# Attention kernel: scores, diagonal blocks and turned maxima share one ring of three PSUM banks, drained by ScalarE alone

**Trace summary.** The page is one execution under the profiler, slowest core; times in us unless marked ns, Lnnn a source line. Parts: engine busy times, 40 slices in busy tenths (PEclk is TensorE's granted clock), DMA queues, the critical chain, the costliest instruction groups (busy, mean ns, idle before and its releaser), DMA issues. The chain is left out here.

```text
span 2626.4 us, 40901 instructions
## 1 busy us (share of the span) xinstructions
PE 2451.9 (93%) x12710; PEld 1034.0 (39%) x12710; DVE 2078.3 (79%) x3876; ACT 1840.8 (70%) x3608; POOL 1290.8 (49%) x1107
## 2 busy tenths in 40 slices
PE   5878759999999999999999999999886999999998
PEld 3333312333333333333333333333223666666665
DVE  5988878888888888888888888888755787888875
ACT  3666605888888888888888888888743555555554
POOL 3656642535435344353453543534314677777774
PEclk9677757999999999999999999999986999999999
DMA  4777884756647557466474564755302112212110
GB/s 151 240 249 246 266 162 133 149 117 138 142 97 159 120 122 159 98 142 138 110 163 105 137 143 98 162 117 113 88 25 66 51 57 57 57 55 57 57 45 18
DMA packets 273769, 315.54 MB, mean 120 GB/s; under 512 B 38032, under 2 KB 182160, under 8 KB 273424
## 3 DMA queue, kind: packets, MB, share of 16 engines
q1 hardware_dynamic: 264336, 304.54, 48.1%
q10 hardware_dynamic: 9216, 8.39, 0.9%
HBM read 225.78 MB, written 85.46 MB: 119 GB/s over the span
## 5 line engine op out<-in xcount | busy, mean ns | idle before, releaser
L897 DVE CUSTOM_DVE_ANT_0 unread<-max_ps,toeplitz_sb 128x1024 bf16<-128x1024 f32 x1024 | 1219.6, 1222 | 263.8 <-PE max_ps L732 260.0
L844 ACT ACTIVATE probs<-score_ps 128x512 f32<-128x512 f32 (+1 forms) x2048 | 1074.5, 589 | 207.7 <-PE score_ps L761 122.2
L732 PE MATMUL max_ps<-k_low,q_low 96*128 96x512 bf16 x2048 | 719.7, 393 | 27.4 <-DVE ident_bf L888 17.9
L696 POOL TENSOR_TENSOR diag<-diag,diag_decay 128x512 f32<-128x512 f32 x240 | 305.1, 1271 | 840.6 <-ACT diag L852 828.0
L789 PE MATMUL pv_ps<-probs,v 128*32 128x512 f32 x4096 | 546.9, 606 | 0.0
L756 PE MATMUL score_ps<-q_up,k_up 99*128 99x512 bf16 (+3 forms) x1280 | 411.1, 322 | 14.3 <-ACT probs L844 13.4
L761 PE MATMUL score_ps<-q_low,k_low 99*128 99x512 bf16 (+3 forms) x1280 | 406.6, 319 | 6.1 <-ACT probs L844 5.0
L705 POOL TENSOR_TENSOR diag<-diag,shift 128x512 f32<-128x512 f32 x256 | 334.1, 1305 | 86.0 <-DVE diag L931 66.1
L1335 PE MATMUL gu_ps<-wgu_t,turned 128*128 128x512 f32 (+1 forms) x768 | 316.3, 562 | 0.8 <-DVE hid L1550 0.8
L756 PEld LDWEIGHTS score_ps<-q_up,k_up 99*128 99x128 bf16 x1280 | 123.2, 97 | 458.9 <-ACT probs L844 434.0
L732 PEld LDWEIGHTS max_ps<-k_low,q_low 96*128 96x128 bf16 x2048 | 197.5, 98 | 188.0 <-DVE row_max L897 86.6
(11 more groups left out here) (154 smaller groups left out, 2845.5 us busy)
## 6 DMA issues: line engine op xcount, KB each, us to landing
shift<-max_whole_dram SPq DMA_DIRECT2D x64, 1024.0 KB, 7.6
splits<-parts SPq DMA_DIRECT2D x128, 384.0 KB, 2.7
q_low<-splits SPq DMA_DIRECT2D x192, 128.0 KB, 7.1
k_low<-splits SPq DMA_DIRECT2D x192, 128.0 KB, 8.3
q_up<-splits SPq DMA_DIRECT2D x192, 128.0 KB, 9.3
k_up<-splits SPq DMA_DIRECT2D x192, 128.0 KB, 10.2
v_padded<-v_out SPq DMA_DIRECT2D x64, 256.0 KB, 3.7
v<-v_padded SPq DMA_DIRECT2D x32, 512.0 KB, 12.1
```

Source lines behind the costliest of these rows:

```text
L696: nc.gpsimd.tensor_tensor(diag[:, g % 2], diag[:, g % 2], diag_decay[:].unsqueeze(1).broadcast_to([P, UH, P]), ALU.mult).then_inc(diag_dec ...
L732: mm = pe.matmul(max_ps[:, i % 2, half * HALF:(half + 1) * HALF], low[0][u][0:KROWS, h, qb * P:(qb + 1) * P], low[1][u][0:KROWS, h, half * ...
L844: nc.scalar.activation(probs[:, g % PROBS, h, first:end], score_ps[:, i % 2, first:end], ACT.Exp).then_inc(exp_done, 1)
L897: nc.vector.tensor_tensor_reduce(unread[:, i % 2, :], max_ps[:, i % 2, :], toeplitz[:, at:at + S], 1.0, -3.0e38, ALU.mult, ALU.max, row_ma ...
```

**Timings so far.**

- time, median of 3 runs: 2623.03 us (2622.95 to 2626.25)
- the profiled execution: 2628.24 us, span 2626.4 us
- TensorE busy: 2451.9 us, 93%
- VectorE busy: 2078.3 us, 79%
- ScalarE busy: 1840.8 us, 70%
- GpSimd busy: 1290.8 us, 49%
- in 590 to 1860 us of the span (1270 us): TensorE, VectorE, ScalarE, GpSimd busy: 1261.9, 1044.6, 1090.2, 546.4 us
- granted TensorE clock in that stretch: 1.00

**Computes.**

```python
t = jnp.arange(s, dtype=jnp.float32)
decay = jnp.exp(-LAMBDA_DECAY * jnp.abs(t[:, None] - t[None, :]))
scores = jnp.einsum('bhqd,bhkd->bhqk', qh, k_rec) / math.sqrt(d)
attn = jax.nn.softmax(scores * decay[None, None, :, :], axis=-1)
out = jnp.einsum('bhqk,bhkd->bhqd', attn, v_rec)
...
x = x + ga * attention(h)                     # h: layernorm(x) * (1 + ca) + sa
h = _layernorm(x, axis=-1) * (1 + cb) + sb
x = x + gb * feed_forward(h)                  # fp4 rounding of inputs and weights
```

**Modification.** The two score banks and the side bank become one tensor of three banks. One list, ring_order, gives every score tile, diagonal block and turned set of maxima its place; TensorE writes place n into bank n modulo 3 once place n - 3 is drained, and ScalarE drains all places in this order. So ScalarE copies a diagonal block after the second exponential of a step (and after the diagonal exponential that stands there) and no longer after the fourth; it copies the turned maxima, which VectorE did, and in the last two units also the diagonal blocks, which VectorE had read from PSUM and multiplied in one operation and now multiplies in place. In a diagonal step the exponential leaves the diagonal block out: in two pieces where the block lies inside the tile. The copies of the value products come one exponential into the following step instead of at the end of a step.

```diff
     PROBS = 4
     DIAG_EXP = 1
+    RING = 3
...
     max_ps = st.enter_context(nc.psum_tensor("max_ps", [P, 2, S], F32))
-    score_ps = st.enter_context(nc.psum_tensor("score_ps", [P, 2, HALF], F32))
-    side_ps = st.enter_context(nc.psum_tensor("side_ps", [P, UH, P], F32))
+    score_ps = st.enter_context(nc.psum_tensor("score_ps", [P, RING, HALF], F32))
     pv_ps = st.enter_context(nc.psum_tensor("pv_ps", [P, HALF], F32))
-    turned_max = side_ps[0:3 * UH * TILES, 0, 0:P // 2].bitcast(BF16)
-    turned_whole = side_ps[0:UH * TILES, 1, :]
...
+    def ring_order_table():
+
+        return {tile: i for i, tile in enumerate(ring_order())}
...
+    def ring_order():
+
+        yield "turn", 0
+        yield "diagonal", 0, 0
+        for unit in range(UNITS * B):
+            for g in range(STEPS):
+                for h in range(UH):
+                    yield "score", unit, g, h
+                    if h == 1 and g < STEPS - 1 and is_diagonal(g + 1):
+                        yield "diagonal", unit, g + 1
+                    if h == 1 and g == STEPS - 1 and unit < UNITS * B - 1:
+                        yield "diagonal", unit + 1, 0
+                if g == 9 and unit < UNITS * B - 1:
+                    yield "turn", unit + 1
...
             nonlast = unit < UNITS * B - 1
             if unit > 0:
 
-                sp.wait_ge(exp_done, SCORE_TILES * unit)
-                sp.wait_ge(diag_copied, 2 * DIAG * unit)
+                sp.wait_ge(ring_drained, ring_at["score", unit, 0, 0])
                 load_shift(unit, 1)
...
         def decay_diagonal(unit, g):
             n = diagonals_before(unit, g)
-            pool.wait_ge(diag_copied, n + 1)
+            pool.wait_ge(ring_drained, ring_at["diagonal", unit, g] + 1)
...
         def shift_diagonal(unit, g):
             n, hf, at = diagonals_before(unit, g), g // TILES, g % DIAG * P
-            pool.wait_ge(diag_copied if unit >= LATE else diag_decayed, n + 1)
+            if unit < LATE:
+                pool.wait_ge(diag_decayed, n + 1)
+            else:
+                pool.wait_ge(late_decayed, n - 2 * DIAG * LATE + 1)
...
+        def ring_free(*tile):
+            at = ring_at[tile]
+            if at >= RING:
+                pe.wait_ge(ring_drained, at - RING + 1)
+            return at % RING
...
         def turn_maxima(unit):
             pe.wait_ge(max_parts_ready, 3 * (unit + 1))
-            if unit > 0:
-                pe.wait_ge(diag_copied, 2 * DIAG * unit - DIAG)
-            pe.transpose(turned_max, max_parts[:].rearrange("p t n -> p (t n)"), ident_bf[:])
-            pe.transpose(turned_whole, row_max[:, unit % 2], w["ident"][:]).then_inc(max_turn_ready, 1)
+            bank = score_ps[:, ring_free("turn", unit), :]
+            pe.transpose(bank[0:3 * UH * TILES, 0:P // 2].bitcast(BF16),
+                         max_parts[:].rearrange("p t n -> p (t n)"), ident_bf[:])
+            pe.transpose(bank[0:UH * TILES, P:2 * P], row_max[:, unit % 2], w["ident"][:]).then_inc(ring_ready, 1)
...
-            bank_was_free(pe, exp_done, unit, SCORE_TILES, i)
+            slot = ring_free("score", unit, g, h)
             if turn > q0:
-                mm = pe.matmul(score_ps[:, i % 2, 0:turn - q0], up[1][u % 2][:, h, ks],
+                mm = pe.matmul(score_ps[:, slot, 0:turn - q0], up[1][u % 2][:, h, ks],
...
-            mm.then_inc(scores_ready, 1)
...
-            pe.wait_ge(diag_copied, diagonals_before(unit, g))
+            slot = ring_free("diagonal", unit, g)
             for h in range(UH):
-                mm = pe.matmul(side_ps[:, h, :], low[1][u][0:KROWS, h, ks], low[0][u][0:KROWS, h, ks],
+                mm = pe.matmul(score_ps[:, slot, h * P:(h + 1) * P], low[1][u][0:KROWS, h, ks], low[0][u][0:KROWS, h, ks],
                                start=True, stop=True)
-            mm.then_inc(diag_ready, 1)
+            mm.then_inc(ring_ready, 1)
...
-            pe.wait_ge(exp_done, SCORE_TILES * unit + UH * (g + 1))
+            pe.wait_ge(ring_drained, ring_at["score", unit, g, UH - 1] + 1)
...
         def exp(unit, g, h):
-            i = UH * g + h
-            first = P if is_diagonal(g) and g % DIAG == 0 else 0
-            end = HALF - P if is_diagonal(g) and g % DIAG == DIAG - 1 else HALF
-            act.wait_ge(scores_ready, SCORE_TILES * unit + i + 1)
-            nc.scalar.activation(probs[:, g % PROBS, h, first:end], score_ps[:, i % 2, first:end],
-                                 ACT.Exp).then_inc(exp_done, 1)
+            at = ring_at["score", unit, g, h]
+            block = g % DIAG * P
+            pieces = [(0, block), (block + P, HALF)] if is_diagonal(g) else [(0, HALF)]
+            act.wait_ge(ring_ready, at + 1)
+            for first, end in pieces:
+                if first < end:
+                    op = nc.scalar.activation(probs[:, g % PROBS, h, first:end], score_ps[:, at % RING, first:end],
+                                              ACT.Exp)
+            op.then_inc(ring_drained, 1)
 
         def copy_diagonal(b, u, g):
-            n = diagonals_before(UNITS * b + u, g)
-            act.wait_ge(diag_ready, n + 1)
+            n, at = diagonals_before(UNITS * b + u, g), ring_at["diagonal", UNITS * b + u, g]
+            act.wait_ge(ring_ready, at + 1)
             if n >= 2:
                 act.wait_ge(diag_exp_done, n - 1)
-            nc.scalar.activation(diag[:, g % 2], side_ps[:], ACT.Copy).then_inc(diag_copied, 1)
+            nc.scalar.activation(diag[:, g % 2].rearrange("p h n -> p (h n)"), score_ps[:, at % RING, :],
+                                 ACT.Copy).then_inc(ring_drained, 1)
+
+        def copy_turned(unit):
+            at = ring_at["turn", unit]
+            bank = score_ps[:, at % RING, :]
+            act.wait_ge(ring_ready, at + 1)
+            if unit > 0:
+                act.wait_ge(max_rows_loaded, 16 * 6 * unit)
+                act.wait_ge(max_stored, 16 * unit)
+            nc.scalar.activation(max_turned[:], bank[0:3 * UH * TILES, 0:P // 2].bitcast(BF16),
+                                 ACT.Copy).then_inc(max_turn_copied, 1)
+            nc.scalar.activation(max_whole[:], bank[0:UH * TILES, P:2 * P], ACT.Copy).then_inc(max_turn_copied, 1)
+            act.wait_ge(max_turn_copied, 2 * (unit + 1))
+            act.sem_inc(ring_drained, 1)
...
                     act.wait_ge(pv_done, STEPS * unit + g - PROBS + 1)
                 for h in range(UH):
                     exp(unit, g, h)
+                    if h == 0 and g == 2 and not first:
+                        copy_out(unit - 1, 1)
+                    if h == 0 and g == TILES + 2:
+                        copy_out(unit, 0)
                     if h == DIAG_EXP and not (first and g == 0) and is_diagonal((g - 1) % STEPS):
                         diagonal_exp(*steps_back(b, u, g, 1))
-                if is_diagonal((g + 1) % STEPS) and unit + (g == STEPS - 1) < LATE:
-                    copy_diagonal(*steps_on(b, u, g))
-                if g == 1 and not first:
-                    copy_out(unit - 1, 1)
-                if g == TILES + 1:
-                    copy_out(unit, 0)
-
+                    if h == 1 and is_diagonal((g + 1) % STEPS) and not (last and g == STEPS - 1):
+                        copy_diagonal(*steps_on(b, u, g))
+                if g == 9 and not last:
+                    copy_turned(unit + 1)
+
+        copy_turned(0)
         copy_diagonal(0, 0, 0)
...
-        def copy_turned(unit):
-            dve.wait_ge(max_turn_ready, unit + 1)
-            dve.wait_ge(max_rows_loaded, 16 * 6 * unit)
-            if unit > 0:
-                dve.wait_ge(max_stored, 16 * unit)
-            nc.vector.tensor_copy(max_turned[:], turned_max).then_inc(max_turn_copied, 1)
-            nc.vector.tensor_copy(max_whole[:], turned_whole).then_inc(max_turn_copied, 1)
-
         def decay_diagonal(b, u, g):
-            n = diagonals_before(UNITS * b + u, g)
-            dve.wait_ge(diag_ready, n + 1)
-            dve.wait_ge(diag_exp_done, n - 1)
-            nc.vector.tensor_tensor(diag[:, g % 2], side_ps[:], diag_decay[:].unsqueeze(1).broadcast_to([P, UH, P]),
-                                    ALU.mult).then_inc(diag_copied, 1)
+            dve.wait_ge(ring_drained, ring_at["diagonal", UNITS * b + u, g] + 1)
+            nc.vector.tensor_tensor(diag[:, g % 2], diag[:, g % 2], diag_decay[:].unsqueeze(1).broadcast_to([P, UH, P]),
+                                    ALU.mult).then_inc(late_decayed, 1)
...
                         maxima(ahead[0], ahead[1], ahead[2] + i)
                     if not last and (g, i) in SPLIT_AT:
                         split_maxima(*following, SPLIT_AT.index((g, i)))
-                    if not last and (g, i) == (10, 0):
-                        copy_turned(unit + 1)
```

More of the change, by code:

```diff
@@ L555, in attend_stage @@
         sem("max_scores_ready"), sem("max_parts_ready"), sem("max_rest_ready"))
[L556 to L559, removed]
+    max_turn_copied = sem("max_turn_copied")
```

(36 more changed lines are left out.)

**Predicted.** TensorE was taken to set the pace through most of a unit, with ScalarE running back to back in the diagonal steps. 22 us gained, 10 and 6 lost: 6 us faster, 2617 us, expected between 2599 and 2641.

**After the run.** Run time went down by 1.1%.

The changed kernel takes 2595.75 us (median of 4 runs, 2591.9 to 2596.16), the kernel before 2624.64 us in the same comparison: ratio 0.9885, 95% interval 0.9868 to 0.9902. That is 29 us faster, where 6 us were forecast, and 3 us outside the range given.

A forecast was written before the change was run, and what follows sets the result against it.

The forecast's parts named there:

- The third bank removes two waits: Steps outside the diagonal: a third bank removes TensorE's two drain waits, about 0.09 us in each of 8 steps, 22 us.
- A split exponential is about even: Diagonal steps: splitting an exponential leaves 0.07 us fixed, no more than the 128 columns saved; no gain or loss charged.
- The forecast's way to the other side: Split exponentials on saturated ScalarE: each of 16 costs 0.06 us more, 1 us a unit, time 2640 us; slower had 0.33.
- The diagonal copy waits behind the diagonal exponential: Four full diagonal steps: about 0.18 us lost each, 0.7 us a unit, perhaps half hidden by the ring; 10 us lost.
- The last two units lose 6 us: Last two units: 16 more copies come to ScalarE, about 0.48 us apart; most of these 7 us show, 6 us lost.

**Why the kernel became faster, and why by more than forecast.**

The main cause of the measured 29 us is the third bank for score tiles. With the ring of three banks alone, ScalarE's order and whole exponentials as before, the kernel took 2603.9 us against 2625.8 (ratio 0.9918, 0.9904 to 0.9933): 22 us. By an estimate from the steps (0.12 us in each of some 30 units), about 4 of these 22 us belong to a part of the change that this kernel still has, the turned maxima copied by ScalarE and no longer by VectorE: step 11, where in the trace before TensorE waits for VectorE right behind these copies, went from 3.19 to 3.07 us, with two score banks as with three. No run tries that move alone. The second cause is that ScalarE no longer passes over the diagonal block: split exponentials added to that kernel brought it to 2591.9 us, 12 us more, and added alone to the kernel before they gave 8.8 us (2616.3 against 2625.1, ratio 0.9964, 0.9951 to 0.9977). The new order of ScalarE gives nothing: with ring and pieces the old order took 2591.9 us (0.9872, 0.9858 to 0.9887) and the new one 2595.8 us (0.9885, 0.9868 to 0.9902), which the intervals don't tell apart. So 22 + 12 - 4 is about the 29 measured.

The forecast was 22 us gained by the bank, 10 us lost in the diagonal steps, 6 us lost in the last two units, and nothing from the split. The direction was right. Of the 23 us between forecast and measurement the split exponentials are 12, the diagonal copy's wait some 6 (4 us where 10 were charged), and the last two units with the bank some 6 (22 us where 22 - 6 were forecast). Point by point, with a step's length taken between the starts of two steps' value products:

- **The third bank removes two waits of about 0.05 us in a step outside the diagonal: 22 us. The mechanism was right; that the sum came out at the measured 22 us is luck.** Steps 5 to 8 went from 2.95 to 2.84 us, as forecast, and step 4 from 2.94 to 2.86. In steps 9 and 10 nothing came of it (2.94 to 2.96, 3.14 to 3.13 us), and step 11 goes to VectorE's copies. In step 10 of the changed kernel TensorE's value products wait 0.39 us for ScalarE's copy of the previous ones, which now stands behind the copies of the turned maxima; but with that copy in front of them, in the kernel with the ring alone, the step took 3.18 us, so that it isn't the only thing that holds this step. With the ring alone a unit lost 0.56 us where 0.7 were forecast, 16 us in 29 units. The first unit and the last distances gave 5.6 us more in the two profiled executions, and 1.7 us of that come from the clock, not from the bank: one step of 4.32 us before ran at TensorE's lower clock, and it took 2.92 us also with two banks in the kernel before with split exponentials.
- **A split exponential is about even. This is the step that failed, and the rows of the forecast already refuted it.** Two 512-wide tiles take 0.95 us and two 384-wide ones 0.74: 0.105 us for 128 columns, and 0.475 less 4 times 0.105 leaves 0.055 us fixed, where 0.07 was written and then not set against the 0.105 saved. The saving is 0.05 us a tile, 0.8 us a unit. The changed kernel's trace shows 0.42 us a split tile against 0.475. Measured on the clock, the term that was set to zero was worth 9 to 12 us. The Trainium skill, page Perfetto Trace Analysis, section Optimizing Scalar/DVE Operations, puts ScalarE's overhead per instruction at about 51 ns on PSUM and 93 ns on SBUF. The Trainium skill, page ScalarE: Activation LUTs, section Step-by-step: what each stage is for, has 0.833 ns an element. An estimate from these two pages of the Trainium skill is 0.478 us for 512 columns from PSUM and 0.520 from SBUF. This case agrees with both, at 0.475 and 0.52 us (the diagonal exponential reads SBUF). The forecast's way to the other side, short exponentials dearer than linear, did not happen; its sum was off too, since 1 us in each of 32 units on top of 2617 us is 2649 us and not 2640.
- **The diagonal copy waits behind the diagonal exponential: 10 us lost.** The wait is there, 0.22 to 0.29 us and not 0.18. It comes six times in a unit and not four. With whole tiles the new order cost 12 us (2615.6 against 2603.9 us): the size of the forecast. With split tiles ScalarE has 0.05 us a tile more room, and the new order cost 4 us (2595.8 against 2591.9 us; a unit of 46.59 against 46.48 us in the traces), which the intervals don't tell from nothing. The two terms aren't independent: under the new order the pieces were worth 20 us (2615.6 against 2595.8), because they pay for what the order costs.
- **Two banks would have made the order dear.** The forecast took the mid-step copy to cost only its wait, which holds only where the ring serves it. With scores in two banks, diagonal blocks and turned maxima in the third, and all else as changed, the kernel took 2683.2 us, 58 us above before (1.0219, 1.0202 to 1.0236). Moving the copy forward pushes two exponentials behind the value products, and ScalarE's copies of the turned maxima hold up the step that they fall in (3.95 us against 3.13); two banks can't bridge either.
- **The last two units lose 6 us. The sign was wrong.** The last 32 distances between value products became 5.1 us shorter (84.9 against 90.0 us), and 3.4 us shorter with the ring alone. The forecast counted the instructions that come to ScalarE and not what limited these steps.

The last point can be read from the trace before. There, 24 steps have no maxima work on TensorE, yet outside the diagonal they still took 2.94 us. The timeline of the kernel before, last unit:

```profile
1907.29 0.61 PE L756 MATMUL score_ps<-q_up,k_up 99*128 99x512 bf16 x2
1907.78 2.16 ACT L844 ACTIVATE probs<-score_ps 128x512 f32<-128x512 f32 x4 [0.78 <-PE score_ps L756]
1908.43 0.88 PE L756 MATMUL score_ps<-q_up,k_up 99*128 99x512 bf16 x2 [0.53 <-ACT probs L844]
1909.24 1.06 PE L789 MATMUL pv_ps<-probs,v 128*32 128x512 f32 x8
```

TensorE fills two banks, stands 0.53 us until the exponentials free them, and starts the value products only then; ScalarE in turn has 0.78 us of idle. The two engines take turns. With three banks such steps took 2.46 us (value products at 1870.60 and 1873.07):

```profile
1870.60 1.07 PE L814 MATMUL pv_ps<-probs,v 128*32 128x512 f32 x8
1871.12 3.04 ACT L871 ACTIVATE probs<-score_ps 128x512 f32<-128x512 f32 x6
1871.60 1.54 PE L783 MATMUL score_ps<-q_up,k_up 99*128 99x512 bf16 x4
...
1873.07 1.06 PE L814 MATMUL pv_ps<-probs,v 128*32 128x512 f32 x8
```

Eight steps went from 2.94 to 2.46 us in this way, 3.9 us together. Two more steps of the last unit took 3.97 and 3.91 us before. In the first of them the side bank was to be drained by VectorE, whose turn came behind a rounding of weights; the engines' timelines of the kernel before:

```profile
1886.89 2.59 DVE L1022 TENSOR_TENSOR wdn<-q_low 128x1408 f32<-128x1408 f32 x1
1889.40 0.68 DVE L931 TENSOR_TENSOR diag<-side_ps,diag_decay 128x512 f32<-128x512 f32 x1
```

```profile
1890.13 0.40 PE L773 MATMUL side_ps<-q_low,k_low 96*128 96x128 bf16 x4 [1.67 <-DVE diag L931]
```

With ScalarE as the one that drains, that wait is gone. The second of the two steps has no such wait; it fell into a stretch at TensorE's lower clock, with value products of 1.94 us and not 1.06 (the last section has the window). The two together took 7.9 us before and 6.3 after. Some of the other steps at the end became longer, which makes the sum of 5.1 us. These shares are read from the two traces; no run has one without the other.

**What to carry to other kernels.**

A short wait on a buffer tells of more than itself: where the producer has other work between its bursts, count the buffers that keep the consumer supplied through that work, and look at the stretch with the least other work to see the bare turn-taking (2.94 against 2.46 us a step here). Sharing one ring among several users drained in one order makes a bank freed early useful to the next tile, but then the order of the consumer and the depth of the ring must be judged together. When two terms of a forecast load the same engine, first work out each from the same rows to the end (0.475 less 0.42 us a tile here), and then add them before asking what slack hides: the same pieces were worth 20 us with the new order and 12 us without it. Where a change moves work from one engine to another, look for what the relieved engine had held up (0.12 us in each unit here).

**What the runs showed of the hardware.**

Two short stretches at TensorE's lower clock changed with the timing, which had not been expected. The windows of the kernel before and of the changed kernel at the start of the attention steps (busy us per engine, granted clock, DMA share, GB/s):

```profile
420.00:425.00 5.00, 5.00 (x24) 1.91 (x24) 2.75 (x6) 3.52 (x7) 3.58 (x3) 0.50 1.08 209
425.00:430.00 5.00, 5.00 (x28) 1.48 (x30) 3.18 (x5) 3.77 (x9) 1.49 (x2) 0.87 0.17 59
```

```profile
420.00:425.00 5.00, 5.00 (x33) 2.41 (x32) 3.75 (x7) 4.74 (x17) 4.17 (x4) 0.82 1.08 206
```

At 420 us the clock is at its lower level of 1.2 GHz (0.50) in both kernels. The means of 0.82 and 0.87, worked out as time at 0.50 and at 1.00, put the rise to 2.4 GHz at about 421.8 us in the changed one and 426.3 us in the kernel before; one set of value products takes 1.94 us at the lower level and 1.06 at the upper. And in the last unit of the kernel before the clock fell after TensorE's idle 1.67 us, with a set of value products of 1.94 us in the fallen stretch:

```profile
1882.00:1890.00 8.00, 5.92 (x44) 1.80 (x36) 7.56 (x7) 6.78 (x15) 5.09 (x2) 1.00 0.41 132
1890.00:1894.00 4.00, 3.87 (x24) 1.55 (x24) 2.31 (x4) 2.15 (x5) 2.54 (x2) 0.57 0.04 12
```

The changed kernel has no such stretch before its attention steps end. The Trainium skill, page TensorE: Matmul & The Clock Gate, section What's actually happening, names the same two levels. These rows are compatible with that: 0.57, 0.82 and 0.87 can be means of windows that hold both.
